# Sliding-window attention: products with values grouped by four steps, seven probability buffers

### Which function is being tuned?

```python
qkv = layernorm(x) @ Wqkv                      # q and k: rmsnorm, then rope
mask = (q_idx >= k_idx) & (q_idx - k_idx <= WINDOW - 1)      # WINDOW = 256
scores = einsum('bqhd,bkhd->bhqk', q, k) / sqrt(HD)
probs = softmax(where(mask, scores, -inf))
x = x + einsum('bhqk,bkhd->bqhd', probs, v).reshape(b, s, h) @ Wo
x = x + einsum('bsd,od->bso', ternary(layernorm(x)), ternary(weight) + rram_variation)
```

### What does the change do?

`times_v` is called for four steps together, at every fourth step, and no longer one part per step. At such a step `scores_t` stands behind `scores` and not ahead of it. There are seven probability buffers and not five, so `region_m` grows from 5120 to 5376 columns, and the folded weights lie in `diag`, a buffer that the projections used.

```diff
-NPT = 5
+NPT = 7
+BATCH = 4
...
-        region_m = sb("region_m", [P, 5120])
+        region_m = sb("region_m", [P, 768 * NPT])
...
-        w_fold = region_m[:, 4096:5120].rearrange("p (i n) -> p i n", i=2)
+        w_fold = diag
...
             for s in range(STEPS + PV_LAG + 1):
-                if 0 <= s - ST_LAG < STEPS:
+                n = s - PV_LAG
+                if n % BATCH and 0 <= s - ST_LAG < STEPS:
                     scores_t(s - ST_LAG)
                 if s < STEPS:
                     scores(s)
...
-                n = s - PV_LAG
-                if n > 0:
-                    times_v(n - 1 + n % 2, 1 - n % 2)
+                if n % BATCH == 0 and 0 <= s - ST_LAG < STEPS:
+                    scores_t(s - ST_LAG)
+                if n > 0 and n % BATCH == 0:
+                    for m in range(n - BATCH + 1, n, 2):
+                        for part in range(2):
+                            times_v(m, part)
```

### What did one profiled run look like?

How to read it: one execution, slowest core, us unless ns; L and a number is a source line. 1 busy time by engine, 2 the same in 40 slices (tenths; PEclk the granted TensorE clock), 3 DMA queues, 4 the chain that set the end, 5 groups by cost and what they waited for, 6 DMA issues and landing times.

```text
span 575.6 us, 10469 instructions
## 1 busy us (share of the span) xinstructions
PE 484.5 (84%) x3648; PEld 342.3 (59%) x3648; DVE 383.3 (67%) x808; ACT 211.7 (37%) x464; POOL 226.7 (39%) x351
## 2 busy tenths in 40 slices
PE   1797997997998428879987799697996998878997
PEld 1585886786876215446654466464663656656775
DVE  4788478577377728556858688485874810897894
ACT  2342333233133204445543355343552571322121
POOL 1165388387396104233432244232442472423000
PEclk9998999998999759889997799887997999797999
DMA  8520466553548579684464535643454104302423
GB/s 284 194 73 2 160 205 222 179 177 122 190 151 225 196 195 256 202 211 148 135 182 104 179 102 155 175 130 97 132 147 103 59 21 126 97 19 74 149 91 129
DMA packets 42777, 83.42 MB, mean 145 GB/s; under 512 B 6803, under 2 KB 13747, under 8 KB 42471
## 3 DMA queue, kind: packets, MB, share of 16 engines
q1 hardware_dynamic: 42725, 82.75, 46.9%
HBM read 48.12 MB, written 30.15 MB: 136 GB/s over the span
## 4 chain that ended last, share of the span: by engine, by line
PE 42%; DMA 22%; DVE 13%; SPq 8%; issue 6%; POOL 6%; ACT 3%; DVEq 0%; ACTq 0%; POOLq 0%
PE psum L647 12%; DMA region_w<-max_rows 11%; PE psum L611 9%; PE psum L514 6%; PE psum L582 5%; PE psum L500 4%; DMA region_m<-in_x 4%; PE psum L720 2%; SPq L305 2%; SPq L418 2%; DMA qk_scr<-region_t 2%; POOL normed L942 2%; DVE region_o L1034 2%; DMA rec_bc<-rec_scr 2%; DVE v L1253 1%
## 5 line engine op out<-in xcount | busy, mean ns | idle before, releaser
L838 ACT ACTIVATE region_m<-psum 128x384 f32<-128x384 f32 (+2 forms) x256 | 106.5, 468 | 145.2 <-PE psum L611 145.2
L969 POOL TENSOR_SCALAR_AFFINE_SELECT region_m<-region_m 128x256 f32<-128x256 f32 x128 | 52.1, 407 | 176.7 <-ACT region_m L838 176.4
L647 PE MATMUL psum<-region_m,v 128*32 128x128 f32 (+1 forms) x992 | 114.7, 339 | 0.0
L647 PE MATMUL psum<-region_m,ones 128*32 128x128 f32 (+1 forms) x992 | 114.7, 339 | 0.0
L611 PE MATMUL psum<-region_w 128*128 128x384 f32 (+2 forms) x256 | 82.3, 404 | 29.6 <-DMA region_w<-max_rows 29.6
L500 PE MATMUL psum<-region_t,region_w 128*128 128x512 f32 x384 | 93.7, 401 | 1.4 <-ACT region_t L752 1.4
L1127 DVE COPY_PREDICATED psum<-mask,psum 128x256 f32<-128x256 uint32 x128 | 54.4, 425 | 50.8 <-PE psum L582 35.0
L582 PE MATMUL psum<-region_w 128*128 128x384 f32 (+2 forms) x256 | 72.1, 368 | 18.3 <-DMA region_w<-qk_scr 15.4
L611 PEld LDWEIGHTS psum<-region_w 128*128 128x128 f32 x256 | 41.7, 202 | 72.2 <-issue 39.9
L500 PEld LDWEIGHTS psum<-region_t,region_w 128*128 128x128 f32 x384 | 72.4, 191 | 18.2 <-ACT region_t L752 1.8
L1141 DVE TENSOR_REDUCE neg_max<-psum 128x2 f32<-128x512 f32 x112 | 76.7, 684 | 2.5
(11 more groups left out here) (88 smaller groups left out, 548.3 us busy)
## 6 DMA issues: line engine op xcount, KB each, us to landing
region_w<-qk_scr SPq DMA_DIRECT2D x60, 384.0 KB, 4.8
qk_scr<-half_h SPq DMA_DIRECT2D x56, 256.0 KB
region_m<-in_x SPq DMA_DIRECT2D x32, 256.0 KB, 4.0
qk_scr<-normed SPq DMA_DIRECT2D x28, 256.0 KB
region_o<-normed SPq DMA_DIRECT2D x64, 64.0 KB
rec_bc<-rec_scr SPq DMA_DIRECT2D x8, 512.0 KB
out<-normed SPq DMA_DIRECT2D x16, 256.0 KB, 2.0
qk_scr<-region_t SPq DMA_DIRECT2D x8, 256.0 KB
```

Source lines behind the costliest of these rows:

```text
L647: last = nc.tensor.matmul(psum[32 * r:32 * r + 32, BANK_O + c % 2, at:at + P * width], w, probs, start=start, stop=stop, tile_position=(0, ...
L838: nc.scalar.activation(prob[:, n % NPT, e, 0:cols], psum[:, BANK_ST + e, 0:cols], ACT.Exp, scale=SCALE).then_inc(expd, 1)
L969: nc.gpsimd.affine_select(out=near, in_=near, compare_op=ALU.is_ge, fill=0.0, base=0, pattern=[[0, 2], [1, P]], channel_multiplier=-1).the ...
```

### How fast was the old version?

| | before |
|---|---|
| median of 3 runs | 579.16 us (573.98 to 582.9) |
| the profiled execution's own time | 577.38 us |
| its span | 575.6 us |
| mean granted TensorE clock | 0.92 |
| busy: TensorE matmul, weight load | 484.5 us (84%), 342.3 us (59%) |
| busy: VectorE, ScalarE, GpSimd | 383.3 us (67%), 211.7 us (37%), 226.7 us (39%) |
| chain that ended last | PE 42%, DMA 22%, DVE 13%, SP queue 8%, issue 6%, POOL 6%, ACT 3% |

### Did it help?

Slower: a run takes 3.1% more time than it did.

The changed kernel takes 593.53 us (median of four, 589.51 to 596.34) against 579.74 us before: a ratio of 1.031, with a 95% interval of 1.025 to 1.037. It is slower, by about 14 us. Medians are over all runs of a kernel and ratios over its fast runs alone, so a ratio need not be the quotient of the two medians beside it. The profiled execution has a span of 592.5 us against 575.6 us, at the same mean granted clock (0.922 and 0.920; in the attention alone 0.92 after and 0.91 before), so the clock as a whole does not make the loss.

What follows compares the result with a forecast made beforehand. The prediction took TensorE to bound the attention before the change. Cycles of 7.0 us against 6.7 us add 10 us over 32 cycles, about 7 us returns in waits: net +3 us, 582 us, range 562 to 602 us.

Steps and rivals of the forecast that it cites:

- TensorE limits the kernel before: Attention stretch: TensorE sets the pace at 1.67 us per undisturbed step, and VectorE keeps up.
- each pair of passages between scores and products: TensorE's switches between full-array scores and 32-column products: 0.2 us won per pair, 96 times, 19 us if TensorE stayed the limit.
- the score block: Four score steps in a row: 4.3 us against 3.6 us, the third and fourth at VectorE's pace of 1.1 to 1.3 us.
- ScalarE was called free of waits for the products: Exponentials in the attention: seven probability buffers keep ScalarE from waiting for the products; no time was added.
- the folds and divisions of VectorE: VectorE's extra operations falling into the score block, where nothing hides them: another 0.6 us a cycle, about 600 us.
- the waits for the maxima rows: TensorE's waits of 29.6 us for transfers that do not slow down: slower steps give back about 7 us.
- the buffers and the place of the folded weights: Seven probability buffers and the moved folded weights: the buffers keep ScalarE free of waits, the move costs nothing.
- the net of +3 us: Whole kernel: about 10 us more over 32 cycles, about 7 us back in the waits for the maxima rows.
- the likeliest case: Whole kernel: a time within 2% of the kernel before, chance 0.42.
- The slower end: VectorE's divisions and weight folding exposed in the score block: another 0.6 us a cycle, about 600 us; slower had chance 0.32.

### Why the mechanism was right in part and the size was not

The main cause of the outcome: with the products grouped by four, four score steps stand in a row without the products between them. TensorE alone needs about 3.5 us for such a block, VectorE and ScalarE need more, and TensorE waits for them, 24 us in all where it waited for neither before. The block takes 4.6 to 5.8 us (17 blocks at 4.56 to 4.86 us, 5 at 5.19 to 5.78 us), and a cycle of block and products takes 7.30 us or more where four steps took mostly 6.61 to 7.05 us. The runs show it in two ways. With VectorE's merge and maximum cut to a few columns the same block fell from 4.85 to 4.13 us, with the exponentials cut too to 3.43 us, and the kernel went from 3.1% over the kernel before to 1.7% over it and then to 2.3% under it. And with all the work kept and groups of two, which fit the two pairs of score banks, nothing is lost (571.41 us against 575.06 us).

Point by point:

- The prediction said that TensorE limits the kernel before, with VectorE keeping up. That held: cutting VectorE's work in the kernel before moved it by 0.5% only (570.31 us, ratio 0.995 with an interval of 0.989 to 1.000).
- It valued each pair of passages between scores and products that the grouping saves at 0.2 us, 19 us in all. The products came out at 2.74 us a group against four times 0.78 us before, so 0.4 us for three pairs, or 0.13 us each; the scores gained next to nothing (3.43 to 3.56 us in blocks without waits, four times 0.89 us before). The page "TensorEngine Tiling (Array Packing)" of the Trainium skill, section "Tiling Modes", says that changing the tiling mode drains the engine. The traces agree in kind: the loader's stops with no visible cause ahead of the products fell from 26.9 us to 6.8 us. Those ahead of the transposed scores, which the prediction read as passages too, stayed (39.9 and 40.6 us), so no gain from fewer passages shows there.
- It put the score block at 4.3 us, with VectorE's pace of 1.1 to 1.3 us as the brake on the third and fourth step. The brake was named rightly, the size was not: 4.6 us at least. This is the term that was mis-sized, 10 us forecast and about 21 us measured for the cycles up to step 127. Two things were missing in it. ScalarE was called free of waits for the products, thanks to the seven probability buffers; but TensorE waits for ScalarE, since the transposed scores have one pair of banks, and each waits for the exponentials of the step before, about 0.9 us for two. These waits, 11 us with the last twelve steps, were not in the sum. And the folds and divisions of VectorE, priced only as the strongest way to a slower end, were part of what happened: a fold of 0.90 us ahead of a needed maximum belongs to the block of 4.85 us.
- It expected about 7 us back from the waits for the maxima rows. They fell from 29.6 to 23.4 us in the list of waits, and the lag at those places fell by about 11 us (9 to 14 us by where a cycle is taken to begin). That held in kind, and gave back more than forecast.
- The end was not in the sum. In the last twelve steps there are no scores; groups of four leave the transposed scores alone at ScalarE's pace, and 7.4 us are lost: 3.6 us in waits for exponentials, 1.7 us because one group ran at the lower clock, and most of the other 2.0 us in three parts of products (1.8 us) that stood ahead of that stretch before. With single parts there again, that stretch went from 22.8 to 17.4 us, against 15.4 us before; the total, 2.7% over the kernel before with an interval of 1.7 to 3.8%, is not clearly lower than that of the full change.
- It took the buffers and the place of the folded weights as free. With those alone, the kernel took 575.89 us against 575.38 us, ratio 1.007 (1.002 to 1.012): no part of the main cause, though a few tenths of a per cent stay unexplained.

So the net of +3 us became +14 us. That is inside the stated range, but not the likeliest case, a change within 2%. That it is inside owes as much to the range's width, 20 us to either side, as to the terms: the cycles and the long waits together came to about 10 us where the sum had 3 us, and the end, which the sum did not have, to 7.4 us. The slower end that the prediction named, another 0.6 us a cycle and about 600 us, lay nearer to the outcome than its sum.

What is not settled is how much of the 3.1% is VectorE's and how much ScalarE's. With VectorE's work cut in both kernels, their ratio is 1.023, which the intervals do not tell from 1.031, so the total does not show VectorE's share by itself. The second cut also shortens the path through the exponentials and the end, and the kernel before was not run with the exponentials cut. The cause stands on the blocks in the traces and on the groups of two.

### What carries over to other kernels?

Grouping a consumer lets its producers run in a burst, so price the burst at the pace of every engine that must free a buffer inside it, with the number of buffers there: here two pairs of score banks carry two steps, and four stall. Look at what the moved work was hiding: the products covered the maxima and the exponentials, and at the end of the loop they covered ScalarE alone. Where the engine also waits every few cycles for a transfer, time won or lost in the cycles before is partly returned at that wait: here about 11 of 21 us.

### What did the runs show of the hardware that had not been expected?

After a long wait TensorE ran its next work at the lower clock level (1.2 GHz), so that the wait cost more than its own length. Busy time by stretch in the kernel before, around a wait for the maxima rows (window, length, busy of the five engines with counts, granted clock, DMA share, GB/s):

```profile
300.00:305.20 5.20, 0.00 (x0) 0.00 (x0) 0.93 (x2) 0.00 (x0) 0.29 (x1) 0.77 0.80 181
305.30:309.00 3.70, 3.69 (x18) 2.02 (x19) 3.56 (x9) 0.87 (x2) 0.76 (x2) 0.50 0.06 21
310.00:314.00 4.00, 4.00 (x57) 2.49 (x56) 3.67 (x11) 2.20 (x6) 1.59 (x5) 1.00 0.59 147
```

TensorE did nothing for 5.2 us, then was granted 0.50 with work all the time, and then 1.00. The changed kernel shows the same after such a wait: a granted clock of 0.50 from 311.00 to 317.40 us, and right behind it a group of products that took 3.57 us and not 2.74 us, its matmuls of 128 columns at 0.42 us each up to 319 us and at 0.27 us after. The clock fell there too after short waits: in the last twelve steps TensorE stood still for 1.4 us within a block of 4.0 us (475.33 to 479.35 us), and most of the next group ran at the lower level, 4.4 us and not 2.7 us. It did not fall after the block behind that one, in which TensorE waited 1.6 us.
